# Attention with two-part operands: score and maximum products in two 64-row tiles of the array, maxima over two banks, outputs in one block behind the fourth maximum

## The chip, the cores and the metric

The program runs on one core of one Trainium2 chip. The metric is device time in microseconds (us); the kernel before has a median of 1278.76 us over three runs (1278.35 to 1281.34). Engines are called PE (TensorE; PEld is its weight loads), DVE (VectorE), ACT (ScalarE), POOL (GpSimd) and SP (SyncE, which here only issues DMAs).

## The reference, cut to what matters

A sequence of 2048 tokens with 128 features goes through a long-convolution block, then through attention with 16 heads of 8 features, then through a mixture of 8 experts. Only the attention is touched. (The reference shapes the batch as it comes: one sequence of 2048.)

```python
h = _layer_norm(x, ln1_g, ln1_b)
q = ((x @ wq + bq) * HEAD_DIM ** (-0.5)).reshape(b, s, N_HEADS, HEAD_DIM)   # here x is h
k = (x @ wk + bk).reshape(b, s, N_HEADS, HEAD_DIM)
v = (x @ wv + bv).reshape(b, s, N_HEADS, HEAD_DIM)
scores = jnp.einsum('bqhd,bkhd->bhqk', q, k)
p = jax.nn.softmax(scores, axis=-1)
o = jnp.einsum('bhqk,bkhd->bqhd', p, v).reshape(b, s, d)
```

## The kernel before, in words

**Operands** (attention_operands, lines 777 to 957). PE turns the normed tokens, forms q and k in 8 products of 512 columns, and each of these is split into three bf16 parts whose sum is the float32 value: first part on ACT (line 874), the rest on DVE (line 912), second part on ACT (line 864), third part on POOL (line 847). SP stores the parts to DRAM (line 837), 8 stores in all, and the block ends when they have landed.

**Attention** (function attention). A head's operands lie on partitions: 72 rows hold the 3 x 3 products of parts times 8 features, so that one product over 96 rows (72 used) gives the float32 score. q_op has three more rows, from row 96 on, with the negated maxima in three bf16 parts; k_op has ones there. A product over all 128 rows thus gives score minus maximum.

The work is a sequence of 256 steps (16 heads x 16 tiles of 128 keys, L1282 to L1303). A step does three things, each for another tile:
- scores (L1242): for 128 keys and all 2048 queries, keys on partitions, four products of 512 columns into ps_s, two halves of two banks; ACT takes the exponential of a half (1024 columns, L1161) into prob.
- maxima (L1254), AHEAD = 19 steps ahead: for 128 queries and all 2048 keys, queries on partitions, four products into ps_m, a ring of three banks; DVE reduces each bank to its maximum (L1202). After 16 steps DVE negates the maxima of the head (L1210), POOL splits them in three (L1128 to L1134), PE turns them (L1261), ACT copies them (L1168) and SP writes them as rows of q_op (L1070).
- outputs (L1271): prob times v, float32, four products of 32 columns of the array side by side, each recorded as two, summed over the 16 steps of a head in ps_o.

Order on PE in a step, written out by hand (L1292 to L1299): one maximum product, two score products, one maximum product, two score products, two maximum products, then the four output products of the tile before. The engine takes its instructions in this order; each carries its wait for a semaphore. Score products of a half wait for the exponential of the same half one step earlier (exp_done, L1239); a maximum product waits for the reduction three banks earlier (max_done, L1253); the outputs wait for the exponentials of their tile (L1269).

The first AHEAD + 1 = 20 steps hold maxima alone; then come 240 full steps, in 5 turns of a loop with 48 steps each, then 15 steps with scores and outputs alone. What follows (heads' outputs, router, experts) is not touched. Each head's operands are loaded by SP with 4 DMAs (L1059, L1064), up to three heads ahead.

## Time and profile before

| | |
|---|---|
| median of 3 runs | 1278.76 us (1278.35 to 1281.34) |
| span of the profiled execution | 1275.9 us |
| time outside the span, against the median | 2.9 us |
| busy: PE, DVE, ACT, POOL | 90%, 81%, 62%, 10% of the span |
| granted TensorE clock, mean | 0.942 |

The span runs from the first to the last instruction. Attention takes its middle: the first maximum product starts at 246.73 us, the last score product at 1028.7 us. Busy shares are of the whole span, and matmuls are pipelined (a record of one lasts longer than the time that it keeps the next one waiting), so a busy share of PE does not say that PE is at its limit; distances between starts do.

### The profile page before, as it was taken

To read this page: it belongs to the slowest core of one execution; us is meant where nothing else is said; L and a number is where in the kernel's file an instruction comes from. 1 tells how busy PE (TensorE), PEld (TensorE's weight loads), DVE (VectorE), ACT (ScalarE), POOL (GpSimd) and SP (SyncE) were. 2 spreads that over 40 slices of the span, in tenths; PEclk is the share of its full clock that TensorE was granted. 3 is DMA by queue.
4 is the path that set the end of the run, shared out by engine and by line. 5 is a ranking of instruction groups with operands and counts; after the bars stand their busy time and mean duration, and the time that the engine had idled before them with its cause. 6 is when DMAs were issued, how large, how long until landed. Compare 5 with 4: busy or idle time off the path is not lost. (4 is left out here: it accounts for less than half of the span.)

```text
span 1275.9 us, 20261 instructions
## 1 busy us (share of the span) xinstructions
PE 1154.1 (90%) x6116; PEld 538.1 (42%) x6190; DVE 1032.4 (81%) x1712; ACT 788.8 (62%) x1006; POOL 131.3 (10%) x212
## 2 busy tenths in 40 slices
PE   5799993499999999998999999999999968999994
PEld 2588882112333233332333233323333235777773
DVE  5876668598999799997999799988999577677677
ACT  4652522205766666765766666766766846898874
POOL 1400004711000000000000000000000006221110
PEclk9989996658999999998999999999999988999998
DMA  5140300500000000000000000000000201322001
GB/s 138 69 129 8 69 1 9 175 20 1 23 2 22 24 1 22 22 6 19 22 1 22 24 2 21 22 17 8 22 3 1 66 7 34 118 74 74 33 33 34
DMA packets 25328, 44.66 MB, mean 35 GB/s; under 512 B 5908, under 2 KB 19412, under 8 KB 23280
## 3 DMA queue, kind: packets, MB, share of 16 engines
q1 hardware_dynamic: 21965, 42.11, 11.0%
q10 hardware_dynamic: 3228, 1.18, 0.5%
q8 instruction: 64, 1.05, 0.3%
q14 instruction: 39, 0.32, 0.1%
q0 software_dynamic: 32, 0.00, 0.0%
HBM read 33.40 MB, written 5.37 MB: 30 GB/s over the span
## 5 line engine op out<-in xcount | busy, mean ns | idle before, releaser
L1202 DVE TENSOR_REDUCE at_maxes<-ps_m 128x1 f32<-128x512 f32 x1040 | 668.2, 687 | 93.0 <-PE ps_m L1254 90.9
L1161 ACT ACTIVATE at_prob<-ps_s 128x1024 f32<-128x1024 f32 x512 | 496.5, 1021 | 222.1 <-PE ps_s L1242 210.2
L1254 PE MATMUL ps_m<-so_k,so_q 96*128 96x512 bf16 x1040 | 377.5, 401 | 30.9 <-DMA so_k<-scr_k 18.1
L1242 PE MATMUL ps_s<-so_q,so_k 128*128 128x512 bf16 x950 | 290.8, 382 | 4.4 <-issue 0.5
L1271 PE MATMUL ps_o<-at_prob,so_v 128*32 128x512 f32 x2048 | 275.7, 608 | 0.6 <-ACT at_prob L1161 0.6
L1254 PEld LDWEIGHTS ps_m<-so_k,so_q 96*128 96x128 bf16 x1040 | 101.0, 97 | 347.3 <-DVE at_maxes L1202 223.9
L1242 PEld LDWEIGHTS ps_s<-so_q,so_k 128*128 128x128 bf16 x1024 | 98.5, 99 | 106.2 <-ACT at_prob L1161 19.8
L1632 ACT ACTIVATE ex_hid<-ps_h,ex_b_e 128x512 f32<-128x512 f32 x128 | 90.5, 707 | 31.7 <-PE ps_h L1810 29.2
L1633 ACT ACTIVATE ex_hid_hi<-ps_h,ex_b_e 128x512 fp32r<-128x512 f32 x128 | 91.1, 711 | 0.0
L1271 PEld LDWEIGHTS ps_o<-at_prob,so_v 128*32 128x32 f32 x2048 | 40.6, 108 | 111.1 <-issue 109.1
L1594 DVE TENSOR_TENSOR ex_hid_lo<-ex_hid,ex_hid_hi 128x512 fp32r<-128x512 f32 x112 | 84.2, 793 | 0.0
L1128 POOL TENSOR_TENSOR so_neg_parts<-at_neg,at_zeros 128x16 bf16<-128x16 f32 x16 | 3.5, 222 | 571.1 <-DVE at_neg L1210 571.1
L1810 PE MATMUL ps_h<-h_T_hi,ew_w_hi 128*128 128x512 f32 x128 | 51.9, 405 | 2.0 <-PEq L1321 1.9
L1737 DVE TENSOR_TENSOR ex_y_gated<-ps_y,ex_gate_b 128x512 f32<-128x512 f32 x28 | 19.3, 691 | 41.4 <-PE ps_y L1836 41.4
L1833 PE MATMUL ps_y<-ex_hid_hi,ew_w_hi 128*128 128x512 f32 x128 | 50.9, 398 | 0.0
L1810 PE MATMUL ps_h<-h_T_lo,ew_w_hi 128*128 128x512 f32 x128 | 50.8, 397 | 0.0
L1810 PE MATMUL ps_h<-h_T_hi,ew_w_lo 128*128 128x512 f32 x128 | 50.7, 396 | 0.0
L446 ACT ACTIVATE hy_buf_b<-hy_ps 128x512 f32<-128x512 f32 x24 | 18.1, 752 | 52.4 <-PE hy_ps L690 34.0
L1833 PE MATMUL ps_y<-ex_hid_hi,ew_w_lo 128*128 128x512 f32 x128 | 50.0, 391 | 0.0
L482 DVE COPY hy_buf_b<-hy_ps 128x512 f32<-128x512 f32 x24 | 19.3, 806 | 27.2 <-PE hy_ps L690 15.6
L1836 PE MATMUL ps_y<-ex_hid_lo,ew_w_hi 128*128 128x512 f32 x128 | 37.8, 403 | 2.1 <-DVE ex_hid_lo L1594 1.6
L446 ACT ACTIVATE hy_buf_a<-hy_ps 128x512 f32<-128x512 f32 x26 | 22.9, 882 | 24.6 <-PE hy_ps L620 13.7
(271 smaller groups left out, 1054.4 us busy)
## 6 DMA issues: line engine op xcount, KB each, us to landing
ex_gate_b<-scr_gate SPq DMA_DIRECT2D x8, 1024.0 KB, 4.7
so_q<-scr_q SPq DMA_DIRECT2D x16, 288.0 KB
so_k<-scr_k SPq DMA_DIRECT2D x48, 96.0 KB
ew_w<-in_L_ffn_w_dram SPq DMA_DIRECT2D x16, 256.0 KB, 3.5
hy_m_fwd<-in_c_fwd_dram SPq DMA_DIRECT2D x1, 2112.0 KB, 8.0
hy_m_inv_i<-in_c_inv_dram SPq DMA_DIRECT2D x1, 2112.0 KB, 8.6
hy_spec_re<-hy_spec_re SPq DMA_DIRECT2D x2, 1056.0 KB, 7.1
hy_spec_im<-hy_spec_im SPq DMA_DIRECT2D x2, 1056.0 KB, 11.7
```

The lines of the kernel that those rows point to most:

```text
L446: act.activation(dst, src, ACT.Copy).then_inc(act_taken, 1)
L1161: act.activation(prob[n % 3][:, 2 * BANK * half:2 * BANK * (half + 1)], ps_s[:, half, :], ACT.Exp)\
L1202: dve.tensor_reduce(maxes[:, n % NT, c:c + 1], ps_m[:, (n * CHUNK + c) % 3, :], AX.X, ALU.max)\
L1242: ins = pe.matmul(ps_s[:, half, BANK * c:BANK * (c + 1)], k_op[b][:, P * k:P * (k + 1)], q_op[b][:, at:at + BANK], start=True, stop=True)
L1254: pe.matmul(ps_m[:, (n * CHUNK + c) % 3, :], q_op[b][0:MROW, P * i:P * (i + 1)], k_op[b][0:MROW, BANK * c:BANK * (c + 1)], start=True, sto ...
L1271: ins = pe.matmul(ps_o[32 * j:32 * j + 32, :], v_op[b][:, k, :], prob[n % 3][:, BANK * j:BANK * (j + 1)], start=(k == 0), stop=(k == NT - 1))
L1594: return eng.tensor_tensor(hid_lo[n % 2][f][:, :], hid[n % 2][f][:, :], hid_hi[n % 2][f][:, :].bitcast(F32), ALU.subtract)
L1632: act.activation(hid[n % 2][f][:, :], ps_h[:, f, :], ACT.Relu, bias=b1_e[b][:, f:f + 1])
L1633: act.activation(hid_hi[n % 2][f][:, :], ps_h[:, f, :], ACT.Relu, bias=b1_e[b][:, f:f + 1])\
L1810: ins = pe.matmul(dst, lhs, rhs, start=(i == 0), stop=(i == len(terms) - 1))
L1833: pe.matmul(dst, w[p][:, f, :], hid_hi[n % 2][f][:, :], start=(f == 0 and p == "hi"), stop=False)
L1836: ins = pe.matmul(dst, w["hi"][:, f, :], hid_lo[n % 2][f][:, :], start=False, stop=(f == FT - 1))
```

## The change: what it does

q and k are split into two parts of type float32r (four bytes) in place of three bf16 parts: ACT writes the first part straight from PSUM, DVE the second one, POOL none; the factor of q goes into its weights. A head's operands then take 2 x 2 x 8 = 32 rows. They lie twice in q_op and k_op, from row 0 (with two rows of negated maxima behind them, 34 rows, for the scores) and from row 64 (with one row of zeros, 33 rows, for the maxima). A head is loaded with 6 DMAs. The score products use rows 0 to 33, the maximum products rows 64 to 96.

ps_s becomes a ring of three single banks and ACT takes the exponential of each bank (512 columns, four a step). ps_m becomes two halves of two banks and DVE reduces a half (1024 columns, two a step). The order on PE in a step becomes: score 0, maximum 0, score 1, maximum 1, score 2, maximum 2, maximum 3, outputs of the tile before, score 3. AHEAD is 20, and the negated maxima are turned in step 12 of a head (13 before), by a plain product with an identity of type float32r, between maximum 3 and the outputs.

```diff
-        self.q = [sb(f"q{b}", [P, L], BF16) for b in range(G)]
-        self.k = [sb(f"k{b}", [P, L], BF16) for b in range(G)]
+        self.q = [sb(f"q{b}", [P, L], F32R) for b in range(G)]
+        self.k = [sb(f"k{b}", [P, L], F32R) for b in range(G)]
         self.v = [sb(f"v{b}", [P, NT, 32], F32) for b in range(G)]
-        self.neg_parts = sb("neg_parts", [P, P], BF16)
-        self.ident_b = sb("ident_b", [P, P], BF16)
...
         for b in range(G):
-            link(pool.memset(self.q[b][:, :].bitcast(F32), 0.0))
-            link(pool.memset(self.k[b][:, :].bitcast(F32), 0.0))
-            link(pool.memset(self.k[b][MROW:MROW + PARTS, :], 1.0))
+            link(pool.memset(self.k[b][ROWS:ROWS + PARTS, :].bitcast(F32), 1.0))
+            link(pool.memset(self.q[b][MAX_AT + ROWS:MAX_AT + ROWS + 1, :].bitcast(F32), 0.0))
+            link(pool.memset(self.k[b][MAX_AT + ROWS:MAX_AT + ROWS + 1, :].bitcast(F32), 0.0))
             link(pool.memset(self.v[b][:, :, :], 0.0))
...
-                act.activation(part[name][:, 1, cols(n)], full[name][:, cols(n)], ACT.Copy).then_inc(second_ready, 1)
+            act.wait_ge(scaled_ready, 1)
             for m, (n, name) in enumerate(names):
-                if name == "q":
-                    act.wait_ge(dve_taken, u.taken("D", u.number(f"q{n}") + 1))
-                else:
-                    act.wait_ge(pe_unit, u.number(f"k{n}") + 1)
...
-                second(m)
+                act.wait_ge(pe_unit, u.number(f"{name}{n}") + 1)
+                act.activation(part[name][:, 0, cols(n)], bank(f"{name}{n}"), ACT.Identity, bias=bias[name][:, 0:1])\
+                   .then_inc(hi_ready, 1)
...
-            rest(2 * CHUNK - 1)
+            for m, (n, name) in enumerate(names):
+                dve.wait_ge(hi_ready, m + 1)
+                dve.scalar_tensor_tensor(out=part[name][:, 1, cols(n)], in0=bank(f"{name}{n}"),
+                                         scalar=bias[name][:, 0:1], in1=part[name][:, 0, cols(n)].bitcast(F32),
+                                         op0=ALU.add, op1=ALU.subtract).then_inc(lo_ready, 1)
             for n in range(4):
                 dve.wait_ge(pe_unit, u.number("v", n) + 1)
...
-PARTS = 3
+PARTS = 2
 ROWS = PARTS * PARTS * HD
-MROW = 96
-assert ROWS <= MROW
+MAX_AT = 64
+assert ROWS == 32
 G = 3
-AHEAD = NT + 3
+AHEAD = NT + 4
...
-        ps_s = ctx.enter_context(nc.psum_tensor("ps_s", [P, 2, 2 * BANK], F32))
-        ps_m = ctx.enter_context(nc.psum_tensor("ps_m", [P, 3, BANK], F32))
+        ps_s = ctx.enter_context(nc.psum_tensor("ps_s", [P, 3, BANK], F32))
+        ps_m = ctx.enter_context(nc.psum_tensor("ps_m", [P, 2, 2 * BANK], F32))
         ps_o = ctx.enter_context(nc.psum_tensor("ps_o", [P, BANK], F32))
-        ps_t = ps_s[:, 1, 0:P // 2].bitcast(BF16)
-        q_op, k_op, v_op, neg_parts, ident_b = so.q, so.k, so.v, so.neg_parts, so.ident_b
...
-        N_LOAD = 4
-        TURN = 13
-        FREE_SCORE, FREE_MAX, FREE_PROB = 2, 3, 3
+        N_LOAD = 6
+        TURN = 12
+        TURN_AT = CHUNK - 1
+        FREE_SCORE, FREE_MAX, FREE_PROB = 3, 2, 3
...
-                q = scr["q"][bass.ds(h, 1)].rearrange("o e a t -> (o e a) t")
-                sp.dma_start(q_op[b][0:ROWS, :],
-                             q.rearrange("(o r) t -> o r t", o=1).to_broadcast([PARTS, PARTS * HD, L]))\
-                  .then_inc(op_loaded[b], 16)
-                for c in range(PARTS):
-                    k = scr["k"][bass.ds(h, 1), :, c:c + 1].rearrange("o e c t -> (o e) c t")
-                    sp.dma_start(k_op[b][PARTS * HD * c:PARTS * HD * (c + 1), :],
-                                 k.to_broadcast([HD, PARTS, L]))\
+                k = scr["k"][bass.ds(h, 1)].rearrange("o e c t -> (o e c) t")
+                for base in (0, MAX_AT):
+                    sp.dma_start(k_op[b][base:base + ROWS, :].bitcast(F32),
+                                 k.rearrange("(o r) t -> o r t", o=1).to_broadcast([PARTS, PARTS * HD, L]))\
                       .then_inc(op_loaded[b], 16)
+                    for a in range(PARTS):
+                        q = scr["q"][bass.ds(h, 1), :, a:a + 1].rearrange("o e a t -> (o e) a t")
+                        at = base + PARTS * HD * a
+                        sp.dma_start(q_op[b][at:at + PARTS * HD, :].bitcast(F32), q.to_broadcast([HD, PARTS, L]))\
...
                 pool.tensor_tensor(part[0], neg[:, :], zeros[:, :], ALU.add).then_inc(neg_chain, 1)
-                pool.wait_ge(neg_chain, h * 3 + 1)
-                pool.tensor_tensor(neg[:, :], neg[:, :], part[0], ALU.subtract).then_inc(neg_chain, 1)
-                pool.wait_ge(neg_chain, h * 3 + 2)
-                pool.tensor_tensor(part[1], neg[:, :], zeros[:, :], ALU.add).then_inc(neg_chain, 1)
-                pool.wait_ge(neg_chain, h * 3 + 3)
-                pool.tensor_tensor(part[2], neg[:, :], part[1], ALU.subtract).then_inc(neg_ready, 1)
+                pool.wait_ge(neg_chain, h + 1)
+                pool.tensor_tensor(part[1], neg[:, :], part[0].bitcast(F32), ALU.subtract).then_inc(neg_ready, 1)
             split_neg(0)
...
         def _(act):
-            def exps(s, n):
-                for half in range(2):
-                    act.wait_ge(score_ready, s * 2 + (half + 1))
-                    if half == 0:
+            def exps(s, n, units=range(CHUNK)):
+                for c in units:
+                    act.wait_ge(score_ready, s * CHUNK + (c + 1))
+                    if c == 0:
                         act.wait_ge(pv_done, s + 1)
-                    act.activation(prob[n % 3][:, 2 * BANK * half:2 * BANK * (half + 1)], ps_s[:, half, :], ACT.Exp)\
+                    act.activation(prob[n % 3][:, BANK * c:BANK * (c + 1)], score_bank(n, c), ACT.Exp)\
                        .then_inc(exp_done, 1)
...
-            take_neg(0, first=True)
+            take_neg(0, 0, 0, first=True)
             exps(0, 0)
             with act.Fori(0, loops) as it:
...
-                    exps(it * body + (q + 1), q + 1)
+                        exps(it * body + (q + 1), q + 1, range(0, 2))
+                        take_neg(it * G + (q // NT + 1), q + 1)
+                        exps(it * body + (q + 1), q + 1, range(2, CHUNK))
+                    else:
+                        exps(it * body + (q + 1), q + 1)
                     if q % NT == NT - 1:
                         take_out(it * G + q // NT, it, q // NT)
...
-                for c in range(CHUNK):
-                    dve.wait_ge(max_mm, t * CHUNK + (c + 1))
-                    dve.tensor_reduce(maxes[:, n % NT, c:c + 1], ps_m[:, (n * CHUNK + c) % 3, :], AX.X, ALU.max)\
+                for half in range(2):
+                    dve.wait_ge(max_mm, t * 2 + (half + 1))
+                    dve.tensor_reduce(maxes[:, n % NT, half:half + 1], ps_m[:, half, :], AX.X, ALU.max)\
                        .then_inc(max_done, 1)
...
         def _(pe):
-            def scores(s, n, halves=range(2)):
+            def score(s, n, c):
                 b, k = n // NT % G, n % NT
-                for half in halves:
-                    pe.wait_ge(exp_done, s * 2 + (half + 1))
-                    for c in range(2):
-                        at = BANK * (2 * half + c)
-                        ins = pe.matmul(ps_s[:, half, BANK * c:BANK * (c + 1)], k_op[b][:, P * k:P * (k + 1)],
-                                        q_op[b][:, at:at + BANK], start=True, stop=True)
-                    ins.then_inc(score_ready, 1)
-            def max_scores(t, n, it, banks=range(CHUNK)):
+                pe.wait_ge(exp_done, s * CHUNK + (c + 1))
+                pe.matmul(score_bank(n, c), k_op[b][0:ROWS + PARTS, P * k:P * (k + 1)],
+                          q_op[b][0:ROWS + PARTS, BANK * c:BANK * (c + 1)], start=True, stop=True)\
+                  .then_inc(score_ready, 1)
+            def max_score(t, n, it, c):
                 b, i = n // NT % G, n % NT
-                if i == 0 and banks[0] == 0:
+                if i == 0 and c == 0:
                     pe.wait_ge(op_loaded[b], (it + n // NT // G + 1) * (16 * N_LOAD))
-                for c in banks:
-                    pe.wait_ge(max_done, t * CHUNK + (c + 1))
-                    pe.matmul(ps_m[:, (n * CHUNK + c) % 3, :], q_op[b][0:MROW, P * i:P * (i + 1)],
-                              k_op[b][0:MROW, BANK * c:BANK * (c + 1)], start=True, stop=True).then_inc(max_mm, 1)
-            def turn_neg(h, s):
+                if c % 2 == 0:
+                    pe.wait_ge(max_done, t * 2 + (c // 2 + 1))
+                rows = slice(MAX_AT, MAX_AT + ROWS + 1)
+                ins = pe.matmul(ps_m[:, c // 2, BANK * (c % 2):BANK * (c % 2 + 1)], q_op[b][rows, P * i:P * (i + 1)],
+                                k_op[b][rows, BANK * c:BANK * (c + 1)], start=True, stop=True)
+                if c % 2 == 1:
+                    ins.then_inc(max_mm, 1)
+            def turn_neg(h, s, n, c=TURN_AT):
                 pe.wait_ge(neg_ready, h + 1)
-                pe.wait_ge(exp_done, s * 2 + 2)
-                pe.transpose(ps_t[:, 0:P], neg_parts[:, :], ident_b[:, :]).then_inc(neg_turned, 1)
+                pe.wait_ge(exp_done, s * CHUNK + (c + 1))
+                pe.matmul(score_bank(n, c)[:, 0:P], neg_parts[:, :], ident_r[:, :], start=True, stop=True)\
+                  .then_inc(neg_turned, 1)
             def outputs(s, n, h):
...
-                pe.wait_ge(exp_done, s * 2 + (FREE_SCORE + 2))
+                pe.wait_ge(exp_done, s * CHUNK + (FREE_SCORE + CHUNK))
                 for j in range(CHUNK):
                     ins = pe.matmul(ps_o[32 * j:32 * j + 32, :], v_op[b][:, k, :],
...
-            scores(0, 0)
+            for c in range(CHUNK):
+                score(0, 0, c)
             with pe.Fori(0, loops) as it:
                 for q in range(body):
                     n = q + 1
+                    s = it * body + n
                     if n % NT == 0:
                         pe.wait_ge(row_loaded, it * (16 * G) + (n // NT + 1) * 16)
                     m = n + AHEAD
-                    turned = q % NT == TURN
-                    if turned:
-                        turn_neg(it * G + (q // NT + 1), it * body + n)
-                    max_scores(it * body + m, m, it, [0])
-                    scores(it * body + n, n, [0])
-                    max_scores(it * body + m, m, it, [1])
-                    if turned:
+                    t = it * body + m
+                    for c in range(CHUNK - 1):
+                        score(s, n, c)
+                        max_score(t, m, it, c)
+                    max_score(t, m, it, CHUNK - 1)
+                    if q % NT == TURN:
+                        turn_neg(it * G + (q // NT + 1), s, n)
+                    outputs(it * body + q, q, it * G + q // NT)
+                    if q % NT == TURN:
                         pe.wait_ge(neg_T_ready, it * G + (q // NT + 2))
-                    scores(it * body + n, n, [1])
-                    max_scores(it * body + m, m, it, [2, 3])
-                    outputs(it * body + q, q, it * G + q // NT)
+                    score(s, n, CHUNK - 1)
             for s in range(loops * body + 1, N_STEP):
-                scores(s, s)
+                for c in range(CHUNK - 1):
+                    score(s, s, c)
                 outputs(s - 1, s - 1, NH - 1)
+                score(s, s, CHUNK - 1)
             outputs(N_STEP - 1, N_STEP - 1, NH - 1)
...
```

## Rows read from the trace of the kernel before

**Rows 1.** Page, costliest groups: line engine op, out<-in, shapes, count | busy, mean ns | idle before, releaser.
```profile
L1202 DVE TENSOR_REDUCE at_maxes<-ps_m 128x1 f32<-128x512 f32 x1040 | 668.2, 687 | 93.0 <-PE ps_m L1254 90.9
L1161 ACT ACTIVATE at_prob<-ps_s 128x1024 f32<-128x1024 f32 x512 | 496.5, 1021 | 222.1 <-PE ps_s L1242 210.2
```
**Rows 2.** Windows, 240 full steps, then last 15: us, busy (count) by engine, clock, DMA, GB/s.
```profile
298.64:998.10 699.46, 683.55 (x3770) 208.08 (x3840) 620.88 (x972) 475.89 (x508) 17.02 (x73) 0.99 0.05 14
998.10:1029.60 31.50, 30.51 (x182) 6.01 (x188) 17.60 (x5) 29.35 (x32) 0.00 (x0) 1.00 0.29 66
```
**Rows 3.** Timeline of two full steps: start us, us, engine, line, op, names, count [idle before].
```profile
605.30 0.59 PE L1254 MATMUL ps_m<-so_k,so_q 96*128 96x512 bf16 x2
...
605.83 1.06 PE L1271 MATMUL ps_o<-at_prob,so_v 128*32 128x512 f32 x8
606.82 0.10 PEld L1254 LDWEIGHTS ps_m<-so_k,so_q 96*128 96x128 bf16 x1 [0.84 <-DVE at_maxes L1202]
...
607.25 2.59 DVE L1202 TENSOR_REDUCE at_maxes<-ps_m 128x1 f32<-128x512 f32 x4 [0.24 <-PE ps_m L1254]
...
607.76 1.94 ACT L1161 ACTIVATE at_prob<-ps_s 128x1024 f32<-128x1024 f32 x2 [0.90 <-PE ps_s L1242]
...
611.50 1.06 PE L1271 MATMUL ps_o<-at_prob,so_v 128*32 128x512 f32 x8
```
**Rows 4.** Timeline of the step in which a head's maxima are turned.
```profile
423.83 1.06 PE L1271 MATMUL ps_o<-at_prob,so_v 128*32 128x512 f32 x8
...
426.86 1.07 PE L1271 MATMUL ps_o<-at_prob,so_v 128*32 128x512 f32 x8
```
**Rows 5.** Timeline where the loop of 48 steps jumps back.
```profile
432.54 1.06 PE L1271 MATMUL ps_o<-at_prob,so_v 128*32 128x512 f32 x8
...
436.08 0.10 PEld L1254 LDWEIGHTS ps_m<-so_k,so_q 96*128 96x128 bf16 x1 [3.39 <-issue]
```
**Rows 6.** Timeline of the first two-part products of the experts, at full clock.
```profile
1237.16 0.50 PE L1810 MATMUL ps_h<-h_T_hi,ew_w_hi 128*128 128x512 f32 x1
1237.27 0.19 PEld L1810 LDWEIGHTS ps_h<-h_T_lo,ew_w_hi 128*128 128x128 f32 x1
1237.51 0.40 PE L1810 MATMUL ps_h<-h_T_lo,ew_w_hi 128*128 128x512 f32 x1
...
1237.75 0.40 PE L1810 MATMUL ps_h<-h_T_hi,ew_w_lo 128*128 128x512 f32 x1
...
1238.18 0.69 ACT L1632 ACTIVATE ex_hid<-ps_h,ex_b_e 128x512 f32<-128x512 f32 x1 [2.98 <-PE ps_h L1810]
```
**Rows 7.** Groups of instructions: a 512-column ACT copy from PSUM, a 64-column DVE reduction.
```profile
L1173 ACT ACTIVATE at_o_out<-ps_o 128x512 f32<-128x512 f32 x15 | 9.0, 597 | 1.8 <-PE ps_o L1271 0.9
...
L1210 DVE TENSOR_REDUCE at_neg<-at_maxes 128x16 f32<-128x64 f32 x16 | 3.5, 220 | 0.6
```
**Rows 8.** Timeline of the last 15 steps: exponentials, and a score product behind them.
```profile
1012.25 1.94 ACT L1161 ACTIVATE at_prob<-ps_s 128x1024 f32<-128x1024 f32 x2 [0.27 <-PE ps_s L1242]
...
1014.24 0.11 PEld L1242 LDWEIGHTS ps_s<-so_q,so_k 128*128 128x128 bf16 x2 [0.56 <-ACT at_prob L1161]
```
**Rows 9.** Timeline of the first 20 steps, with maxima alone.
```profile
247.38 4.87 DVE L1202 TENSOR_REDUCE at_maxes<-ps_m 128x1 f32<-128x512 f32 x8 [13.42 <-PE ps_m L1254]
...
248.72 0.10 PEld L1254 LDWEIGHTS ps_m<-so_k,so_q 96*128 96x128 bf16 x1 [0.49 <-DVE at_maxes L1202]
```
**Rows 10.** Windows of those steps, and timeline of two-part products at half clock.
```profile
247.38:294.01 46.63, 46.18 (x80) 8.04 (x79) 46.56 (x79) 3.85 (x6) 15.75 (x29) 0.50 0.17 46
...
1059.18 0.77 PE L1810 MATMUL ps_h<-h_T_hi,ew_w_hi 128*128 128x512 f32 x1 [1.88 <-PEq L1321]
...
1059.75 0.63 PE L1810 MATMUL ps_h<-h_T_lo,ew_w_hi 128*128 128x512 f32 x1
```
**Rows 11.** Timeline between the operands and the first maximum product.
```profile
234.84 0.53 SPq L837 DMA_DIRECT2D scr_k<-op_part_k  x1
...
238.48 0.93 SPq L1059 DMA_DIRECT2D so_q<-scr_q  x1
...
246.73 0.13 PEld L1254 LDWEIGHTS ps_m<-so_k,so_q 96*128 96x128 bf16 x2 [18.27 <-DMA so_k<-scr_k]
```

88 lines of the change are left out of this document (34 added, 54 removed).

## The prediction

> **What bounds the kernel now.** I read the page's costliest groups first, then windows cut where the work changes, then single steps. The reader sees attention in nearly all of the large groups, DVE's reductions at the top [rows 1], and might take DVE for the bound. The windows show the stages: 240 full steps in 699.5 us, the last 15 steps in 31.5, 2.10 each [rows 2]. The timeline of single steps says what sets them. From one block of outputs (L1271) to the second one after it is 605.83 to 611.50, so a step takes 2.84 us [rows 3]. DVE idles 0.24 of it, ACT 0.90. PE idles nowhere: eight products of 512 columns follow each other 0.22 apart, from the last of them (it starts 0.38 before the end of the pair at 605.30, so at 605.51) to the outputs it is 0.31, and from the outputs to the next product 1.00 (605.83 to 606.82, although that product's reduction was long done). PE's instruction order is the bound.
> Of the 699.5 us, 240 x 2.84 is 681; one step in 16 turns the maxima and takes 3.03 (423.83 to 426.86) [rows 4], 3 us in all; the rest lies where the loop jumps back, PE idle 3.4 us there with nothing to wait for [rows 5], and stays.
>
> **The change, part by part.** *The full step.* Score and maximum products now lie in different halves of the rows, so a pair of them could run at once, as the four outputs do now (eight records within 1.06 us [rows 3]). PE alone would then need some five slots of 0.23 for the products, 0.31, and 1.00 for the outputs: about 2.5. But the new order adds a ring of waits. Score 2 of a step carries the wait for the exponential of bank 3 of the step before (the ring has three banks), and behind it on PE are queued maximum 2, maximum 3, the outputs and, last, score 3, without which the next exponential of bank 3 can't start. Around the ring, in us:
> - score 3: its weights are now four-byte ones that nothing hides after the outputs. The same situation is the experts' first product after a wait: record 0.50 against 0.40 of the later ones; ACT starts 0.03 behind the end of a record (1237.75 + 0.40 to 1238.18) [rows 6]. Together 0.53.
> - its exponential: 512 columns, 0.60 [rows 7]. The 1024-column one takes 1.02 [rows 1], 0.42 more, so an exponential in a queue costs ACT about 0.54, four of them 2.2 a step: ACT has slack.
> - ACT's end to the weight load of score 2: 1012.25 + 1.94 to 1014.24, 0.05 [rows 8].
> - score 2's weights, then 0.11 later maximum 2's (1237.16 to 1237.27), whose product runs beside score 2's; maximum 3 follows a first product at 0.35 (1237.16 to 1237.51) [rows 6]: 0.46; then 0.31 to the outputs [rows 3]. Together 0.77.
> - outputs to score 3: 1.00 [rows 3].
> Sum 2.95 us, against 2.84: 240 x 0.11 = +26 us. What bounds this from both sides: were both exposed weight loads free (0.11 at score 3; 0.22 at score 2 and maximum 2), 2.62; were the pairs not to overlap at all, 3.04 (below). I take 2.95, since its terms are rows of the same instructions, and for this case alone 2.85 to 3.00.
> The Trainium skill, TensorE: Matmul & The Clock Gate, section The mechanism (Part 3), has a weight load overlap a product in flight only in another row group. The experts' load at 1237.27 falls inside the product of 1237.16 to 1237.66 in the same rows [rows 6], so this trace disagrees; by that rule maximum 3's load would not hide either, and the sum would be 0.11 higher.
>
> *Hidden in the step.* Reductions: a 64-column one takes 0.22 [rows 7], a 512-column one 0.69 [rows 1], so 1024 columns some 1.23, and in a queue 1.13 (queued 512-column ones come every (4.87 - 0.69) / 7 = 0.60 [rows 9]): 2.27 a step for 2.4. DVE is not in the ring, so this gains nothing; its cover is 0.7 us of idle DVE a step. POOL's two operations fewer per head run ahead of the turn and gain nothing either. The six loads of a head (twice the rows, four bytes) start at a head's end and are wanted eleven steps later, over 30 us; uncovered they would cost a few us for each head.
>
> *The turn.* A full-array product between maximum 3 and the outputs: a drain as before the outputs (0.09 of the 0.31), weights 0.11, 128 columns 0.05 to 0.1: 0.3 on the ring against 0.19 now [rows 4]. 15 x 0.1 = +1.5. Before score 3 PE waits for ACT's copy, which is done while the outputs run.
>
> *The last 15 steps.* The ring without maxima: 0.53 + 0.60 + 0.05 + (0.11 + 0.31) + 1.00 = 2.61 against 2.10: 15 x 0.51 = +7.7.
>
> *The first steps, maxima alone.* Now DVE-bound at 0.60 a bank, 2.39 a step, with the granted clock at 0.50 (1.2 GHz) throughout [rows 9, 10]. Two halves instead of three banks shorten the cover: the end of a half's reduction, 0.05 to the load, second product 0.57 behind the first at this clock (1059.18 to 1059.75), its record 0.63 [rows 10], 0.03 to DVE, reduction 1.23: 2.5 a step. 21 x 2.5 less 20 x 2.39: +5; between 0 (DVE-bound, 21 x 2.27) and +6.
>
> *Operands.* POOL's part and one pass of ACT and DVE go, the factor of q costs two small DVE operations under PE's products. Stores grow from 3 to 4 MB, the last one issued at 234.84; loads start at 238.48, the first maximum product at 246.73 [rows 11]. I expect the stores to be the limit and end some 4 us earlier, and two more and larger loads to give 1.5 back: -2.5, between -6 and +2. The fill of POOL stays beside the norm.
>
> Sum against the profiled execution: span 1275.9 + 26 + 1.5 + 7.7 + 5 - 2.5 = 1313.6; with the 2.9 outside the span, 1316.5, or 1278.8 + 37.7 against the median.
>
> **Rivals.** *Pairs one after the other.* The two tiles don't overlap, so the change doesn't do what it says. Then PE's own line counts: 0.35 + 6 x 0.23 + 0.31 + 1.00 = 3.04, and the ring hides in it. +48 + 1.5 + 7.7 + 5 - 2.5: 1338. For: no product of this trace runs in row tiles. Against: the eight output records, four column tiles with two passes each, fit into 1.06, which they could not one after the other [rows 3].
> *The tiles run past each other (other side: faster).* Maxima 2 and 3, in their own half of the array, get past the blocked score 2, so that only score 2 and the outputs stand between the exponential and score 3: the ring is 2.61 a full step as well, and the loop gives 240 x 0.23 = 55 us back: 1278.8 - 55 + 1.5 + 7.7 + 5 - 2.5 = 1235. If instead the exposed loads vanish (2.62 to 2.75) it is 1238 to 1269. It decides from 2.79 a step on: there the loop's gain of 12 us pays for the rest. For: PE loads weights ahead of running products [rows 6]. Against: a load that carries a wait holds back all behind it, as the 3.39 us gap shows nothing slipping in [rows 5], and after the outputs the next load starts only at their end [rows 3].
> The Trainium skill, TensorEngine Tiling (Array Packing), section Key Properties, says that different tiles execute weight loads and matmuls in parallel, and that a change of tiling mode drains the engine. The first half would be this rival; on the second the trace agrees, 0.31 between starts where 0.22 is usual [rows 3].
> *The clock falls.* PE would idle some 0.3 us a step, and stream on fewer rows; with maxima alone the clock stood at 0.50 [rows 10]. Products would take 0.43 and the outputs 1.9: 4 us a step, above 1550. Against: in the last 15 steps PE is idle too and the clock stays 1.00 [rows 2].
>
> **How the numbers follow.** Forecast 0.58 (1292 to 1330 for itself), serial pairs 0.18, faster by tiles or hidden loads 0.18, clock 0.03, something between forecast and no change 0.03. Predicted: 1316.5. The range leaves out the clock, most of the faster case and little above 1338: 1272 to 1342. A measurement tells 0.3%, 3.8 us, from no change: faster 0.19, same 0.04, slower 0.77.
>
> **What would show it.** Outputs to outputs 2.95 us in full steps, 2.6 in the last 15; PE's weight loads idle before score 2, released by the exponentials; score and maximum records overlapping in pairs; DVE idle 0.7 a step; reductions 1.23, exponentials 0.60. I am wrong if maxima 2 and 3 start before score 2, if the load after the outputs lies inside them, or if the step is set by DVE.

## The result, and the profile of the kernel after

The changed kernel takes 1737.32 us (median of 4 runs, 1735.09 to 1737.89), the kernel before in the same session 1278.67 (4 runs): a ratio of 1.358, 95% interval 1.356 to 1.360. It is slower, as forecast, but by 459 us and not by 38, far outside the range of 1272 to 1342, and most of the 459 comes from something that the sum held at nothing. Its profiled execution has a span of 1735.6 us and a mean granted clock of 0.617.

The page of the kernel after: the granted clock in 40 slices of its span (43 us each, tenths of full speed), and the costliest groups with columns as in [rows 1].

```profile
PE   5899449999999999999999999999999999699996
...
PEclk9999765555555555555555555555555555689998
...
L1176 DVE TENSOR_REDUCE at_maxes<-ps_m 128x1 f32<-128x1024 f32 x522 | 614.9, 1219 | 575.2 <-PE ps_m L1226 575.1
L1131 ACT ACTIVATE at_prob<-ps_s 128x512 f32<-128x512 f32 x1024 | 535.5, 597 | 628.0 <-PE ps_s L1213 606.2
L1226 PE MATMUL ps_m<-so_k,so_q 33*128 33x512 f32 x1044 | 630.0, 706 | 28.6 <-DMA so_q<-scr_q 24.4
L1213 PE MATMUL ps_s<-so_q,so_k 34*128 34x512 f32 x1024 | 582.4, 708 | 7.7 <-ACT at_prob L1131 5.8
...
L1246 PE MATMUL ps_o<-at_prob,so_v 128*32 128x512 f32 x2048 | 499.2, 1061 | 0.7 <-ACT at_prob L1131 0.7
```

The clock line says it before any other does: a row of fives under a PE that is busy nine tenths and more. The reduction (1219 ns) and the exponential (597) are what the prediction priced at 1.23 and 0.60; DVE and ACT each sit idle some 600 us (575.2 and 628.0), waiting for PE. One output record has become 1061 ns long.

Windows of the kernel after: the first steps with maxima alone, two stretches of full steps, the last 15 steps; the last three columns are the granted clock, the DMA share and GB/s, as in [rows 2, 10].

```profile
247.00:300.00 53.00, 42.73 (x74) 18.79 (x75) 42.16 (x37) 2.64 (x6) 11.53 (x23) 0.50 0.19 59
600.00:640.00 40.00, 40.00 (x144) 14.52 (x144) 20.36 (x18) 19.20 (x37) 0.29 (x1) 0.50 0.09 29
1300.00:1400.00 100.00, 100.00 (x353) 35.62 (x353) 51.66 (x45) 46.49 (x90) 0.44 (x2) 0.50 0.01 1
1420.00:1480.00 60.00, 60.00 (x180) 19.54 (x182) 19.80 (x5) 31.64 (x61) 0.00 (x0) 0.50 0.15 34
```

Before, the full steps had 0.99 [rows 2]. Now attention has 0.50, the lower of the two levels (1.2 in place of 2.4 GHz), all through but for 3.4 us, with PE's records covering 40.00 of 40.00 us.

One full step of the kernel after, timeline, as [rows 3] before.

```profile
600.17 0.28 PEld L1213 LDWEIGHTS ps_s<-so_q,so_k 34*128 34x128 f32 x1 [1.66 <-issue]
600.18 0.79 PE L1213 MATMUL ps_s<-so_q,so_k 34*128 34x512 f32 x1
...
600.18 0.79 PE L1226 MATMUL ps_m<-so_k,so_q 33*128 33x512 f32 x1
...
600.77 0.62 PE L1213 MATMUL ps_s<-so_q,so_k 34*128 34x512 f32 x1
...
601.00 2.08 ACT L1131 ACTIVATE at_prob<-ps_s 128x512 f32<-128x512 f32 x4 [2.49 <-PE ps_s L1213]
...
601.65 0.29 PEld L1213 LDWEIGHTS ps_s<-so_q,so_k 34*128 34x128 f32 x1 [0.55 <-ACT at_prob L1131]
601.73 0.50 PEld L1226 LDWEIGHTS ps_m<-so_k,so_q 33*128 33x128 f32 x2
...
601.89 2.36 DVE L1176 TENSOR_REDUCE at_maxes<-ps_m 128x1 f32<-128x1024 f32 x2 [2.22 <-PE ps_m L1226]
...
602.88 1.94 PE L1246 MATMUL ps_o<-at_prob,so_v 128*32 128x512 f32 x8
...
604.75 0.28 PEld L1213 LDWEIGHTS ps_s<-so_q,so_k 34*128 34x128 f32 x1 [1.67 <-issue]
```

It is the predicted ring, at the lower clock: score 3 at 600.17, its exponential at 601.00 (0.83 on), the weights of score 2 at 601.65, released by that exponential (0.65), the outputs at 602.88 (1.23), the next score 3 at 604.75 (1.87). The step is 4.58 us, where it was 2.84.

The two products that start together at 600.18 are score 3 and maximum 0: the tiles do run side by side. They do not keep the order of issue, though. Score 0 stands between the two in PE's list, and it starts only at 600.77, behind score 3 in the same tile; maximum 0, in the other tile, has started 0.59 ahead of it. What nothing gets past is a load that waits for a semaphore: maximum 2's load comes at 601.73, 0.08 behind the blocked score 2, although the reduction that it waits for had ended 2.22 before 601.89, at 599.67.

Where the 459.7 us of span are, from outputs to outputs: first maximum product 6.9 later (253.64 against 246.73 [rows 11]) and the first outputs 11.7 later (310.38 against 298.64); full steps 310.38 to 1422.26, 1111.9 against 699.5, +412.4; last steps to the last outputs at 1486.60, 64.3 against 32.8, +31.5; the remaining 4 behind attention. The +412.4 is 239 intervals x (4.573 - 2.836) = +415.1, 15 turns x (0.40 - 0.19) = +3.2, and the stops where the loop jumps back, 12.9 in place of 18.8, -5.9. (The prediction counted 240 steps in the 699.5 us of the kernel before; from first to last outputs they are 239, which makes its stops 18.8 and not 15.5.)

### The profile page after: what moved, and what is told of

Same layout as the page of the kernel before. It is cut to its first block and busy times, and to the rows that moved or that the text cites. A ratio compares the mean times of both kernels' runs of the same rounds, so it can differ in the third digit from the quotient of the medians.

```text
span 1735.6 us, 20288 instructions
## 1 busy us (share of the span) xinstructions
PE 1611.3 (93%) x6194; PEld 751.8 (43%) x6194; DVE 976.8 (56%) x1192; ACT 817.2 (47%) x1506; POOL 118.3 (7%) x172
## 5 line engine op out<-in xcount | busy, mean ns | idle before, releaser
L1176 DVE TENSOR_REDUCE at_maxes<-ps_m 128x1 f32<-128x1024 f32 x522 | 614.9, 1219 | 575.2 <-PE ps_m L1226 575.1
L1131 ACT ACTIVATE at_prob<-ps_s 128x512 f32<-128x512 f32 x1024 | 535.5, 597 | 628.0 <-PE ps_s L1213 606.2
L1226 PE MATMUL ps_m<-so_k,so_q 33*128 33x512 f32 x1044 | 630.0, 706 | 28.6 <-DMA so_q<-scr_q 24.4
L1213 PE MATMUL ps_s<-so_q,so_k 34*128 34x512 f32 x1024 | 582.4, 708 | 7.7 <-ACT at_prob L1131 5.8
L1213 PEld LDWEIGHTS ps_s<-so_q,so_k 34*128 34x128 f32 x1024 | 284.9, 307 | 596.5 <-issue 419.9
L1246 PE MATMUL ps_o<-at_prob,so_v 128*32 128x512 f32 x2048 | 499.2, 1061 | 0.7 <-ACT at_prob L1131 0.7
L1226 PEld LDWEIGHTS ps_m<-so_k,so_q 33*128 33x128 f32 x1044 | 261.4, 309 | 55.6 <-DVE at_maxes L1176 29.4
L1246 PEld LDWEIGHTS ps_o<-at_prob,so_v 128*32 128x32 f32 x2048 | 52.0, 140 | 159.5 <-ACT at_prob L1131 150.9
L1102 POOL TENSOR_TENSOR so_neg_parts<-at_neg,at_zeros 128x16 fp32r<-128x16 f32 x16 | 3.5, 220 | 826.5 <-DVE at_neg L1184 826.5
## 6 DMA issues: line engine op xcount, KB each, us to landing
hy_spec_im<-hy_spec_im SPq DMA_DIRECT2D x2, 1056.0 KB, 11.7
```

The costliest lines, as they stand in the source:

```text
L1131: act.activation(prob[n % 3][:, BANK * c:BANK * (c + 1)], score_bank(n, c), ACT.Exp)\
L1176: dve.tensor_reduce(maxes[:, n % NT, half:half + 1], ps_m[:, half, :], AX.X, ALU.max)\
L1213: pe.matmul(score_bank(n, c), k_op[b][0:ROWS + PARTS, P * k:P * (k + 1)], q_op[b][0:ROWS + PARTS, BANK * c:BANK * (c + 1)], start=True, st ...
L1226: ins = pe.matmul(ps_m[:, c // 2, BANK * (c % 2):BANK * (c % 2 + 1)], q_op[b][rows, P * i:P * (i + 1)], k_op[b][rows, BANK * c:BANK * (c + ...
L1246: ins = pe.matmul(ps_o[32 * j:32 * j + 32, :], v_op[b][:, k, :], prob[n % 3][:, BANK * j:BANK * (j + 1)], start=(k == 0), stop=(k == NT - 1))
```

## Experiments

Single runs have one time beside the kernel before's (medians of 1278 to 1281, single times of 1276.2 to 1282.1); three rounds give an interval. Line numbers move by up to 3 between the kernels below; the names tell the groups. All start from the kernel after unless said.

### e1: 64 filled rows in each tile

Both tiles are 64 rows high, but only 34 and 33 of them held operands. Here the rows between are zeroed (in q and k) and the products take them in, so that each drives 64 rows at the same number of records, waits and columns.

```diff
+            link(pool.memset(self.q[b][:, :].bitcast(F32), 0.0))
+            link(pool.memset(self.k[b][:, :].bitcast(F32), 0.0))
...
-                pe.matmul(score_bank(n, c), k_op[b][0:ROWS + PARTS, P * k:P * (k + 1)],
+                pe.matmul(score_bank(n, c), k_op[b][0:MAX_AT, P * k:P * (k + 1)],
...
-                rows = slice(MAX_AT, MAX_AT + ROWS + 1)
+                rows = slice(MAX_AT, P)
```

> The changed kernel, but the score products run over rows 0 to 63 and the maximum products over rows 64 to 127 (the rows added hold zeros), in place of 34 and 33 rows. Theory A (what the clock is granted by is how many rows of the array the products drive): with all 128 rows driven as a pair the granted clock rises to 1.00 in the full steps, a step takes 2.9 us (the ring as predicted) and the kernel some 1320 us. Theory B (products in row tiles do not count, however many rows): clock 0.50, step 4.57, 1737 us. Theory C (rows with zeros do not count): the same as B.

Measured: 1338.59 us, 399 less, with nothing but zeros added: theory A, and theories B and C fall. The clock rises at 314.6 us, in the first full step, and falls behind each of the loop's four stops, for 7 to 17 us. A window of full steps in e1, and the ring in its timeline:

```profile
320.00:400.00 80.00, 74.07 (x439) 28.32 (x439) 64.37 (x57) 56.89 (x112) 1.18 (x5) 1.00 0.05 16
```
```profile
340.38 0.50 PE L1213 MATMUL ps_s<-so_q,so_k 64*128 64x512 f32 x1
...
340.92 2.06 ACT L1131 ACTIVATE at_prob<-ps_s 128x512 f32<-128x512 f32 x4 [0.85 <-PE ps_s L1213]
...
341.56 0.18 PEld L1213 LDWEIGHTS ps_s<-so_q,so_k 64*128 64x128 f32 x1 [0.66 <-ACT at_prob L1131]
...
342.31 1.07 PE L1246 MATMUL ps_o<-at_prob,so_v 128*32 128x512 f32 x8
343.30 0.18 PEld L1213 LDWEIGHTS ps_s<-so_q,so_k 64*128 64x128 f32 x1 [0.84 <-ACT at_prob L1131]
```

The four parts of the ring are 0.54, 0.64, 0.75 and 0.99, 2.92 in all; predicted were 0.53, 0.65, 0.77 and 1.00. The turn adds 0.26 (predicted 0.3) and the last 15 steps take 2.61 each (predicted 2.61). PE is busy for less of this window (74.07 of 80) than at the low clock, where it was 40.00 of 40: what the edit changed is the rows filled. The time is 18 us over the expected 1320; where e1's time lies stands at the end of the section on why the prediction was wrong.

### e2: the whole array, no row tiles

The same two-part operands and order, but scores over all 128 rows and maxima over 96, one behind the other. A head is loaded once, with three DMAs.

```diff
-                          q_op[b][0:ROWS + PARTS, BANK * c:BANK * (c + 1)], start=True, stop=True)\
+                          q_op[b][:, BANK * c:BANK * (c + 1)], start=True, stop=True)\
...
-                rows = slice(MAX_AT, MAX_AT + ROWS + 1)
+                rows = slice(0, MROW)
```

> The changed kernel without the two row tiles: same two-part operands, same order, same banks, but score products over all 128 rows and maximum products over rows 0 to 95, as before the change (rows not used hold zeros); a head is loaded once. Theory A and B (rows driven, or the tiles): clock 1.00, the pairs run one after the other, a step takes 3.0 us, the kernel some 1335 us. Theory D (four-byte operands keep the clock down): clock 0.50 and, with eight products of 0.43 in a line, a step of 5.9 us, some 2050 us.

Measured: 1350.2 us, 3.07 a step; the serial rival's sum said 3.04. A window of full steps:

```profile
320.00:400.00 80.00, 80.00 (x420) 39.70 (x419) 61.71 (x55) 54.69 (x107) 1.18 (x5) 1.00 0.03 9
```

The clock is 1.00, so theory D falls: four-byte operands do not hold the clock down. Running as pairs is worth 0.15 a step. And with half the loads for a head the first maximum product starts at 248.42, where the kernel after has 253.64.

### e3: 48 full-array products ahead of the first score product

```diff
-            link(pool.memset(self.q[b][MAX_AT + ROWS:MAX_AT + ROWS + 1, :].bitcast(F32), 0.0))
+            link(pool.memset(self.q[b][:, :].bitcast(F32), 0.0))
...
+            for _ in range(48):
+                pe.matmul(ps_o[:, :], ident_r[:, :], q_op[1][:, 0:BANK], start=True, stop=True)
```

> The changed kernel with 48 products of 128 rows x 128 x 512 columns (identity times what lies in q_op, result never used) put on the tensor engine right ahead of the first score product; nothing else changed. Theory E (the clock only fails to rise after the opening stage, and would hold once up): it rises in these products and stays at 1.00, step 2.9 us, kernel some 1335 us. Theory A, B, C: it rises in these products and falls back within the first steps; step 4.57, kernel 1737 us plus 10 to 20 for the products.

Measured: 1674.23 us. Both theories fall in part. Windows of e3 with 34 and 33 filled rows, before and behind 466.3 us, where the clock falls, and its timeline there:

```profile
320.00:460.00 140.00, 129.69 (x760) 49.77 (x762) 110.17 (x97) 100.06 (x196) 1.92 (x8) 1.00 0.06 18
470.00:600.00 130.00, 127.86 (x448) 45.86 (x450) 66.25 (x58) 60.72 (x118) 1.18 (x5) 0.50 0.04 13
```
```profile
465.92 0.63 PE L1213 MATMUL ps_s<-so_q,so_k 34*128 34x512 f32 x1 [1.87 <-issue]
...
468.01 1.93 PE L1246 MATMUL ps_o<-at_prob,so_v 128*32 128x512 f32 x8
471.49 2.08 ACT L1131 ACTIVATE at_prob<-ps_s 128x512 f32<-128x512 f32 x4 [6.31 <-issue]
```

Once raised, the clock stays at 1.00 on the same few rows for 154 us, at 2.92 a step. Then comes the first stop of the loop. PE stands idle 1.87 for nothing that the profile shows, the clock falls at 466.3, ACT stops for 6.31 as well, and the clock does not come back: 4.57 a step to the end. So the same work holds one level or the other, by what came before it.

### e13: e3 without the stops

Of e3, with PE's, ACT's and DVE's attention loops written out (why those three: e10 to e12 below).

```diff
-            with pe.Fori(0, loops) as it:
+            for it in range(loops):
```

> The kernel of e3 (the kernel after, 34 and 33 filled rows, 48 full-array products ahead of the first score product) with PE's, ACT's and DVE's attention loops written out, so that the stops are gone. Theory 1, the stop alone takes the clock: it holds 1.00 from about 312 us to the end of the full steps, at 2.92 a step: attention as in e1 less its stops, 1338 - 30 = about 1308 us in all. Theory 2, so few rows lose it sooner or later: it falls somewhere with no stop there, and the time is between 1400 and 1700.

Measured: 1319.76 us, the full steps at 2.84 and not at the expected 2.92 (e15 comes back to this). Windows of e13, the full steps and the last steps:

```profile
313.00:1013.00 700.00, 646.00 (x3912) 237.99 (x3910) 570.28 (x496) 511.53 (x1000) 10.38 (x43) 1.00 0.07 22
1016.00:1070.00 54.00, 53.31 (x160) 16.73 (x162) 15.24 (x2) 27.42 (x53) 0.00 (x0) 0.50 0.14 32
```

Theory 1 holds for the full steps: 34 and 33 filled rows keep the clock at 1.00 for 700 us when nothing stops PE. When the maximum products end and 34 rows alone are left, it falls within the last steps, 4.07 each; e1, with 64, kept 2.61 there.

### e8: 64 filled rows for the scores alone

e1 with the maxima's rows as in the kernel after.

```diff
-                rows = slice(MAX_AT, P)
+                rows = slice(MAX_AT, MAX_AT + ROWS + 1)
```

> The changed kernel with 64 rows for the score products only; the maximum products keep 33 rows (97 rows driven by a pair; 67 in the changed kernel, 128 in e1). Theory A (rows driven count): the clock is between the two, it may rise in the first steps, or only after a stop of the loop: time between 1337 and 1737 us. Theory B' (only a pair of full tiles counts): clock 0.50, 4.57 a step, 1737 us.

Measured: 1409.98 us, mean clock 0.855. Windows of e8:

```profile
320.00:370.00 50.00, 50.00 (x177) 17.45 (x173) 26.10 (x23) 23.14 (x45) 0.44 (x2) 0.50 0.00 1
375.00:440.00 65.00, 60.17 (x359) 22.86 (x361) 52.56 (x47) 47.20 (x93) 1.02 (x4) 1.00 0.12 36
```

The clock rises late (371.8 us, where e1 rose at 314.6), then falls at each stop and stays down for 10, 113, 7 and 72 us. Away from the stops and the turns steps are 2.92 or 4.57. This is theory A's case between the two; B' falls. With 64 and 33 rows the clock can rise, but in this one run it did so unreliably.

### e4: score 3 ahead of the outputs

Score 3's place on PE, behind the outputs, puts their full 1.87 on the ring. Here it goes ahead of them, but for the step that turns.

```diff
+                        score(s, n, CHUNK - 1)
                         outputs(it * body + q, q, it * G + q // NT)
-                    score(s, n, CHUNK - 1)
```

> The changed kernel with score 3 ahead of the outputs in every step but the one that turns the maxima, in the last 15 steps too. If the ring of waits through the exponential of bank 3 sets the step, it goes: at clock 0.50 the step is then set by PE's own line and by score 0 to exponential 0 to score 3: 1.48 + 0.56 + 1.87 = 3.9 us against 4.57, the last steps 3.8, the kernel some 1575 us. If the step is set by PE's line alone and not by the ring, it stays within 0.1 of 4.57 and the kernel at 1737. Should the clock rise, the step would be 2.5 us and the kernel near 1210.

Measured: 1640.3 us where 1575 was expected, 4.14 a step, clock 0.50 throughout. A step in its timeline:

```profile
601.69 0.79 PE L1213 MATMUL ps_s<-so_q,so_k 34*128 34x512 f32 x1
...
602.60 2.07 ACT L1131 ACTIVATE at_prob<-ps_s 128x512 f32<-128x512 f32 x4 [2.07 <-PE ps_s L1213]
...
603.25 0.28 PEld L1213 LDWEIGHTS ps_s<-so_q,so_k 34*128 34x128 f32 x1 [0.20 <-ACT at_prob L1131]
...
603.97 1.93 PE L1246 MATMUL ps_o<-at_prob,so_v 128*32 128x512 f32 x8
605.83 0.28 PEld L1213 LDWEIGHTS ps_s<-so_q,so_k 34*128 34x128 f32 x1 [1.66 <-issue]
```

The order is worth 0.43 a step at that clock and does not bring the clock back. What sets the step now is the ring that was expected (score 0, its exponential, score 3, outputs), with two parts too short in the expectation: from score 0 to score 3's load it is 1.56 for 1.48, from there to the outputs 0.72 for 0.56. The last 15 steps stay at 4.07 where 3.8 was expected.

### e5: e1 and e4 together

The two diffs above, nothing else.

> Both edits of e1 and e4 on the changed kernel: 64 rows in each tile, and score 3 ahead of the outputs (but in the step of the turn). Theory 1 (with the ring through exponential 3 gone, a shorter one through the first bank is left: score 0's record 0.50, 0.04 and 0.08 to the exponential behind its two waits, 0.60, 0.05, then score 3's weights and product to the outputs 0.41, outputs 1.00): 2.68 a full step against 2.92 in e1, the kernel 1338.6 - 58 = 1281 us. Theory 2 (PE's own line alone is left): 2.4, set by DVE, some 1215 us. Theory 3 (the clock, short of idle time now or not, falls again): 4.14 a step, 1640 us.

Measured: 1278.76 us against 1279.29 for the kernel before: no difference that one run can show. The step is 2.68 as expected, 0.15 under before's, 36 us in all. The later start takes 12.6 of it (first outputs at 311.2), the stops 13 (31.9 for 18.8), the last steps 7.4, the turns 3.

### e7: head 0's operands loaded first, alone

On e1.

```diff
-            for b in range(G):
+            load(0, 0)
+            sp.wait_ge(op_loaded[0], 16 * N_LOAD)
+            for b in range(1, G):
                 load(b, b)
```

> e1 (64 rows in each tile) with SP waiting for the first head's operands before it issues the loads of the next two heads; nothing else. Theory 1 (the two later heads' loads delay the first one's): the first maximum product starts 9 us earlier, at about 245 us, and the kernel takes 1330 against 1338.6 us. Theory 2 (a head's 1 MB in six DMAs with rows read four times over takes 18 us by itself): no earlier start, same time.

Measured: 1329.86 us, the time of theory 1, but the match is luck. The first maximum product starts at 253.07 in place of 255.24, 2.2 earlier and not 9; the other 6.5 us lie in the full steps (3.9, around the stops) and behind attention (2.5), where the edit does nothing. And 2.2 is hardly more than the scatter of that start (253.64 in the kernel after and 255.24 in e1, with the same loads). So the loads behind it cost head 0 some 2 us at most. Of the 18.6 from the first load to the first product in the kernel after (235.03 to 253.64) most goes to head 0's own six transfers; e2, with three, takes 13.1 (235.32 to 248.42) with the other heads' loads behind them.

### e6: e5, e7's load, and the two waits of the first exponential swapped

```diff
+                    if c == 0:
+                        act.wait_ge(pv_done, s + 1)
                     act.wait_ge(score_ready, s * CHUNK + (c + 1))
-                    if c == 0:
-                        act.wait_ge(pv_done, s + 1)
```

> e5 with two more edits: ACT waits for pv_done ahead of score_ready, so that the first exponential of a step carries only the wait for its scores (0.08 shorter in the ring of theory 1: 240 x 0.08 = 19 us), and SP waits for the first head's operands before it issues the loads of the next two (first maximum product some 9 us earlier). Theory 1: step 2.60, kernel 1281 - 19 - 9 = 1253 us, 2% faster than before the change. Theory 2 (the ring isn't what sets e5's step): the swap gives nothing, 1272 us. If the first load is slow because of its own size and not because of the loads behind it, 9 us more.

Measured: 1264.97 us (1264.43 to 1266.55), ratio 0.990 (0.988 to 0.991), where 1253 was expected. The step is 2.60 as theory 1 says, but the first maximum product starts 2.0 earlier and not 9, and the stops take 36.5 where e5 had 31.9. So the order of two waits on an ACT instruction is worth 0.08, all of it on the ring.

### e9: of head 0, the maxima's rows loaded first

The opening needs only rows 64 on, so SP loads those three transfers of head 0, then its scores' rows, and PE's first maximum product waits for the three alone.

```diff
-            load(0, 0)
+            load(0, 0, (MAX_AT,))
+            sp.wait_ge(op_loaded[0], 8 * N_LOAD)
+            load(0, 0, (0,))
```

> e6 with the first head's operands for the maximum products (rows 64 to 95) loaded ahead of those for its score products, which only the first score product waits for. If what delays the first maximum product is the size of what it waits for (e7: the loads behind it are not it), half of it lands some 6 us earlier and the kernel takes 1259 against e6's 1265 us; if it is the number of packets already ahead in the queues, nothing, 1265.

Measured: 1257.99 us (1257.13 to 1258.83), ratio 0.984 (0.982 to 0.986), as expected (1259). The first maximum product starts at 244.84 and the first outputs at 302.92, both 7.5 earlier than in e6.

### e10, e11: PE's loop written out

e10 is e9, e11 the kernel before, each with

```diff
-            with pe.Fori(0, loops) as it:
+            for it in range(loops):
```

> e9 with the tensor engine's loop of 48 steps written out five times, so that the engine never jumps back. In e6 the two steps around each of four jumps took 13.0 us in place of 5.2, since the engine stops for 3.8 us and the clock then falls to half for 7 to 10 us. Theory 1 (the jump is the cause of both): 4 x 7.8 = 31 us less, 1228 us, the clock at 1.00 from the first steps to the end. Theory 2 (the engine must fetch the code anyway): the stops spread over the steps, no gain.

> The kernel before the change with the same edit alone (the tensor engine's loop written out five times). 699.5 us for 240 steps are 681 of steps, 3 of turns and some 16 at the four jumps. Theory 1: 16 us less, 1263 us. Theory 2: no gain, 1279 us. It is the measure for e10: what of its gain has nothing to do with the change.

Measured: 1257.65 (ratio 0.984, 0.982 to 0.986), no gain over e9, and 1276.03 (0.9975, 0.996 to 0.999). The stops stayed in both, at the same steps: theory 1 falls twice. The timeline of e10 at one of them names the engine:

```profile
428.96 0.60 ACT L1147 ACTIVATE at_o_out<-ps_o 128x512 f32<-128x512 f32 x1
...
435.71 2.07 ACT L1134 ACTIVATE at_prob<-ps_s 128x512 f32<-128x512 f32 x4 [6.15 <-issue]
436.35 0.28 PEld L1216 LDWEIGHTS ps_s<-so_q,so_k 64*128 64x128 f32 x1 [6.63 <-ACT at_prob L1134]
436.36 0.79 PE L1216 MATMUL ps_s<-so_q,so_k 64*128 64x512 f32 x1 [6.19 <-ACT at_prob L1134]
```

PE waits for ACT, and ACT, behind its copy at 428.96, waits 6.15 for nothing that the profile shows, at the place where its own loop jumps back. The product after it takes 0.79, so the clock has fallen, and the next step is 4.0 in place of 2.6.

In e11 it is another engine. The waits of e11 between 424 and 443 us (us in total, times, longest):

```profile
PEld ps_m L1254 <- DVE at_maxes L1202: 6.0, 4, 2.9
DVE at_maxes L1202 <- issue: 3.2, 1, 3.2
```

There DVE stands 3.16 with nothing to wait for and PE's load waits 2.9 for it; at the other three jumps DVE's wait is 3.1, 3.3 and 2.9.

### e12: ACT's and DVE's loops written out as well

On e10.

```diff
-            with act.Fori(0, loops) as it:
+            for it in range(loops):
...
-            with dve.Fori(0, loops) as it:
+            for it in range(loops):
```

> On the kernel of e10 (64 filled rows for both products, new order, attention's PE loop written out), ACT's and DVE's attention loops are written out five times as well. Two theories of the stops, where two steps take 9.3 + 4.0 us in place of 5.2, four times in the kernel, with the clock at 0.50 for the second of them. Theory 1 (now the likelier): the engine that stops is ACT, at its own jump back. In e10 PE's jump was gone and the stops stayed, and at 429.6 to 435.7 ACT waits 6.15 us for nothing that the profile shows, while PE waits 6.63 us for ACT. Then all four stops go: 4 x 8.1 = 32 us less, about 1226 us, first to last outputs at 2.60 a step throughout and the clock at 1.00. Theory 2: instructions have to be fetched there, jump or no jump, so straight code stops too, at the same or at other steps: 1250 to 1260. If only ACT's jump goes and DVE's or POOL's is late next: between, with 1 to 3 us left of each stop.

Measured: 1235.38 us (1234.68 to 1235.70), ratio 0.967 (0.965 to 0.968). A window over its full steps:

```profile
310.00:990.00 680.00, 669.93 (x4004) 275.51 (x3997) 579.67 (x493) 532.93 (x1042) 10.59 (x44) 1.00 0.09 26
```

All stops are gone, and the clock is 1.00 from the second full step on. The step had become 2.66, though, which cost 239 x 0.06 = 14 us again: 22 less than e10 where 32 were expected.

The Trainium skill, Runtime: NRT & Kernel Launch, section Instruction fetch mechanics, says that a taken branch whose target lies outside the fetched pages stalls until that page is fetched, and that kernels prefer full unrolling where possible. The pattern agrees (6.15 at ACT's jump in e10, none in e12); that the wait is a fetch, no run here shows.

### e15: e12 with the waits in the first order again

```diff
-                    if c == 0:
-                        act.wait_ge(pv_done, s + 1)
                     act.wait_ge(score_ready, s * CHUNK + (c + 1))
+                    if c == 0:
+                        act.wait_ge(pv_done, s + 1)
```

> The kernel of e12 with the two waits of the first exponential in the first order again (the score's, then the outputs'), everything else the same. In loops the order outputs' wait first saved 0.08 of ACT's start behind the score (2.68 a step in e5, 2.60 in e6); written out, the step is 2.66 in e12, and ACT starts 0.10 behind the end of the score record in place of 0.03, while e13, with the first order and written out, runs its steps at 2.84 where e1 had 2.92. Theory 1: of two waits the one that arrives last must be the one that stands on the instruction itself, and written out the constants change which one that is: the step is 2.60 again, 239 x 0.06 = 14 us less, about 1221 us. Theory 2: the order of the waits is not what sets it: 2.66 to 2.68 a step, 1235 to 1240 us.

Measured: 1222.65 us (1220.49 to 1222.81), ratio 0.955 (0.954 to 0.957), 12.7 less than e12, the step 2.60. A window over the full steps of e15, and the start of its ring:

```profile
310.00:990.00 680.00, 665.44 (x4057) 281.52 (x4055) 590.11 (x532) 533.47 (x1041) 10.60 (x44) 1.00 0.09 26
```
```profile
501.43 0.50 PE L1216 MATMUL ps_s<-so_q,so_k 64*128 64x512 f32 x1
...
501.96 1.09 ACT L1134 ACTIVATE at_prob<-ps_s 128x512 f32<-128x512 f32 x2 [0.53 <-PE ps_s L1216]
```

So the better order of the two waits is one in loops (2.60 in e6 for 2.68 in e5) and the other in straight code (2.60 here for 2.66 in e12); e13, with the score's wait first, gained by straight code as well, 2.84 for e3's 2.92. That it depends on which wait ends up on the instruction was only argued. This is the fastest version found.

### e14: the kernel before with those three loops written out

The edits of e11 and e12 on the kernel before.

> The kernel before with PE's, ACT's and DVE's attention loops written out. Its stops cost about 16 us in all by its profile (the 699.5 us of the full steps less 240 x 2.84 less 3). Theory 1, the stops are ACT's jump as in e12 and PE's as its own profile shows: all go, 1278.6 - 16 = about 1263 us. Theory 2, the order of the kernel before is set by PE alone and its stops are elsewhere: 1273 to 1279, as with PE's loop alone written out (1276).

Measured: 1261.91 us (1260.52 to 1262.44), ratio 0.986 (0.984 to 0.988): 17.5 us less, its stops of 18.8 but for about one. With no stops on either side the change with full rows, the new order and the split load (e15) stands at 1222.65 / 1261.91 = 0.969, from two sessions in which the kernel before took 1279.38 each time.

## Why the prediction was wrong

*The step that failed is the clock.* The sum prices every part of the ring at full clock and gives "The clock falls" 3%. It fell: 0.50 in the full steps, 4.57 a step, +412 of the 459 us there. That the kernel came out slower, as forecast, is mostly this and not the ring.

The rival was there in the right form (fewer rows driven, clock 0.50 as in the opening steps, some 4 us a step, above 1550). Its price was half a us too low. Products of 0.43 and outputs of 1.9 make 4 us as PE's own line, and at this clock too the ring is longer: 0.83, 0.65, 1.23 and 1.87. The argument against it was that PE also idles in the last 15 steps before, at clock 1.00 [rows 2]. That compared idle time, and idle time was not what decided: those products drive all 128 rows. e1 shows that filling the rows with zeros brings the clock back, e2 that the type of the operands has no part in it.

The Trainium skill, TensorE: Matmul & The Clock Gate, section What's actually happening, puts the two levels down to how busy PE has been of late. The trace agrees where PE stood still (e3, e10). In the kernel after it disagrees, if busy is read as records in the profile: they have no gap and the clock is 0.50, as they have none in e2 at 1.00. The measurement decides, and e1, e8 and the kernel after differ in nothing but the rows filled. Rows alone are not all of it either: with maxima alone, where PE waits for DVE bank by bank [rows 9], the kernel before stood at 0.50 on products of 96 rows [rows 10].

*Why it started low and stayed low.* Before attention PE waits for the operands, and both kernels enter it at 0.50 [rows 10]. The kernel before rose as its full steps began; after did not, except for 3.4 us at 757.8. These lie in a stop, and PE's records cover only 2.10 of them:

```profile
757.80:761.20 3.40, 2.10 (x7) 0.65 (x5) 0.00 (x0) 2.11 (x5) 0.00 (x0) 1.00 0.12 51
```

e3 and e13 show that after would have kept 1.00 through its full steps had it once had it and met no stop. The low clock therefore needs both: a start or a stop that takes the clock away, and too few rows to win it back. Whether it is the rows themselves or something that goes with them (the share of the array that is at work, say) stays open.

The rest by its steps:
- The ring. Right: 2.92 in e1 for 2.95. The outputs behind the ring's waits, and score 3 behind the outputs, are its two largest parts, and e4 and e5 take the second away: 2.68.
- Tiles side by side, and maxima 2 and 3 held behind the blocked score 2. Right (601.65, 601.73). But a product does get past one that only waits for its own tile (maximum 0 past score 0, 600.18 and 600.77); in this order that saves nothing on the ring. "The tiles run past each other", as the rival meant it, past the blocked score 2, is out. "Pairs one after the other" is out as well; e2 shows its price, 3.07 for 3.04.
- Exposed weight loads. Right: 0.54 from the load to the exponential in e1.
- Turn and last steps. Right at full clock: 0.26 for 0.3, and 2.61 for 2.61 a step.
- The first steps. Right: reductions at 257.43 and 259.96 in the kernel after, 2.53 a step for 2.5.
- Operands. A term of the sum mis-sized: -2.5 expected, +6.9 measured. The stores did end earlier, as said (last issued at 228.54, before at 234.84 [rows 11]), and the loads started at 235.03 for 238.48; but from there to the first product it took 18.6 us where before it took 8.2. The 1.5 allowed for larger loads was some 10; e7 leaves 2 of them at most to the other heads' loads, and e2 and e9, whose first product waits for half the transfers, start it 5.2 earlier than the kernel after and 7.5 earlier than e6.
- The stops. "Stays" was wrong at full clock. In e10, with e1's rows and the new order, each takes 13.3 for two steps of 5.2, 8.1 in all, four times, against 18.8 in the kernel before. The prediction put them on PE alone [rows 5]; e11 keeps 16.5 of them with PE's jump gone, and there PE waits for DVE, which stands 3.2 at its own jump; e14 loses them with ACT's and DVE's gone too. So beside PE's stop the kernel before must already have had DVE's. In the ring every exponential is waited for, and ACT's jump is paid in full.

Without the clock the sum was 1316.5, a span of 1313.6; e1, where the clock is mended and all else is the change, took 1338.59, a span of 1336.7. The 23.1 between the spans:
- The first outputs come 13.3 later than before's (311.98 for 298.64) where the terms gave 2.5: 10.8, the loads most of it.
- The full steps (311.98 to 1047.82) take 735.8, 36.4 more, where the terms gave 27.5: 8.9. The stops and the first step, still at the low clock, take some 33.5 in place of 18.8; the ring and the turns take some 6 less than predicted.
- The last steps: 0.9 more than the term.
- Behind attention: the remaining 2.5.

One slip changes nothing: the chances of the three slower cases (0.58, 0.18, 0.03) add up to 0.79, where the prediction has 0.77.
